# Three of nine deformable-convolution taps computed by TensorE and VectorE, six gathered, in two halves

### What is the reference?

```python
def _L3_conv_ref(x, w1, bn1_g, ..., woff, boff, w2, dcn_b, ..., w3, ...):
    ...
        def _dcn(h, woff, boff, w2, b2):
            off = conv3x3(h, woff) + boff
            o = off[:, :18].reshape(B, 9, 2, H, W)
            mask = jax.nn.sigmoid(off[:, 18:])
            y = o[:, :, 0] + base_y[None]
            x = o[:, :, 1] + base_x[None]
            samp = _bilinear(h, y, x) * mask[:, None]   # 4 corners, zero outside
            out = jnp.einsum('bckhw,ock->bohw', samp, w2.reshape(w2.shape[0], w2.shape[1], 9))
            return out + b2[None, :, None, None]
    h = relu(bn1(conv1x1(x, w1)))       # 32 channels
    h = _dcn(h, woff, boff, w2, dcn_b)
    h = relu(bn2(h))
    h = bn3(conv1x1(h, w3))             # 128 channels
    return relu(h + x)
```

### Which lines change?

Taps 0 to 5 are gathered as before, 48 indirect DMAs, first the 24 of image half 0 and then the 24 of half 1. Taps 6 to 8 are computed without a gather. For each position the nine weights of a span of 8 rows (a hat function of y, times the mask), x and a 0/1 row that names the span are put into columns, transposed on TensorE, copied to SBUF, stored in a DRAM table of 42 rows per half, and read back by DMA broadcast over partitions. ScalarE turns x minus column into a hat function, VectorE multiplies it with the row weights, three products with the transposed image give the sample of each of four spans, VectorE keeps the right span, and one 128-row product sums the spans and convolves. Six such units (3 taps x 2 halves) are interleaved with the patches of the gathers. The closing stages run by halves.

```diff
+KG = 6
+KD = TAPS - KG
+SPAN = 8
...
+HOTS = COLS * KD
+ROWS = HOTS + 4 * KD
+ITEMS = 2 * (KD + 1)
+SETS = 3
...
+        lanes = [G[:, KG * T * 128:KG * T * 128 + 4 * HALF], Y[:].rearrange("p n a b -> p (n a b)")[:, 0:4 * HALF],
+                 work[:, QT * 128 + 384:QT * 128 + 384 + 4 * HALF]]
+        X = [lane[:, 0:HALF] for lane in lanes]
+        M = [lane[:, HALF:3 * HALF] for lane in lanes]
+        hot = [lane[:, 3 * HALF:4 * HALF] for lane in lanes]
...
+        parts = [(0, 0, 2, 0, 4), (0, 2, 4, 0, 4), (0, 4, 6, 0, 4),
+                 (1, 0, 2, 0, 4), (1, 2, 4, 0, 4), (1, 4, 5, 0, 4), (1, 5, 6, 0, 2), (1, 5, 6, 2, 4)]
...
-            sp.wait_ge(S["ob"], 4)
-            sp.dma_start(half_of(out, 0), half_of(res, 0)).then_inc(S["stored"], 16)
-            sp.wait_ge(S["stored"], 16 * 2)
+            def kept(h):
+                sp.wait_ge(S["rows"], h + 2)
+                sp.dma_start(rowmem[h], half_of(rows, h)).then_inc(S["rows_st"], 16)
+            def edge_lane(h):
+                sp.wait_ge(S["rows_st"], 16 * h + 16)
+                at = rowmem[h, 0:HOTS].rearrange("(d j) n -> j d n", j=COLS)
+                for to, j in ((Xp[h], 0), (Mp[h], 1 + SPAN)):
+                    sp.dma_start(to, at[j].unsqueeze(1).to_broadcast([KD, 32, HALF])).then_inc(S[f"edge_dma{h}"], 16)
+            def columns_and_rows(u):
+                h, d = divmod(u, KD)
+                n = u % SETS
+                if u >= SETS:
+                    sp.wait_ge(S["t_ps"], u - SETS + 1)
+                sp.dma_start(X[n], rowmem[h, COLS * d:COLS * d + 1].to_broadcast([128, HALF])).then_inc(S[f"xy_dma{n}"], 16)
+                for c in range(2):
+                    at = COLS * d + 1 + 4 * c
+                    sp.dma_start(half_of(M[n], c), rowmem[h, at:at + 4].unsqueeze(1).to_broadcast([4, 32, HALF])).then_inc(S[f"xy_dma{n}"], 16)
+            def hot_lane(u):
+                h, d = divmod(u, KD)
+                n = u % SETS
+                if u >= SETS:
+                    sp.wait_ge(S["t_ps"], u)
+                at = HOTS + 4 * d
+                sp.dma_start(hot[n], rowmem[h, at:at + 4].unsqueeze(1).to_broadcast([4, 32, HALF])).then_inc(S[f"hot_dma{n}"], 16)
+            def laid_out(h):
+                sp.wait_ge(S["rows"], h + 4)
+                at = half_of(sums_in, h).rearrange("p (t q j) -> p t q j", t=HT, q=4)
+                for quad in range(4):
+                    sp.dma_start(sums[32 * quad:32 * quad + 32, 128 * h:128 * h + 128].rearrange("p (t j) -> p t j", t=HT),
+                                 at[:, :, quad, :]).then_inc(S["laid"], 16)
+            kept(0)
+            edge_lane(0)
+            columns_and_rows(0)
+            hot_lane(0)
+            kept(1)
+            columns_and_rows(1)
+            hot_lane(1)
+            columns_and_rows(2)
+            hot_lane(2)
+            edge_lane(1)
+            columns_and_rows(3)
+            columns_and_rows(4)
+            hot_lane(3)
...
+            pool.wait_ge(S["res"], 2)
+            pool.wait_ge(S["s4a"], 3)
+            g.tensor_copy(image(plain, W), S4[0:32, 0:H, 1:W + 1]).then_inc(S["plain"], 1)
+            g.tensor_copy(edges.rearrange("p (a r x) -> p a r x", a=4, r=4),
+                          S4[0:32, SPAN:H + 1:SPAN, 1:W + 1].unsqueeze(2).to_broadcast([32, 4, 4, W])).then_inc(S["plain"], 1)
             pool.wait_ge(S["table_in"], 16)
-            for n, (k, a, b) in enumerate(parts):
-                if k == 0:
-                    pool.wait_ge(S["ix"], a // HT + 1)
-                for t in range(a, b):
-                    pool.indirect_dma_start(G[:, k, t, :], None, table, bass.IndirectOffsetOnAxis(
-                        ap=ix[:, TAPS * t + k:TAPS * t + k + 1], axis=0)).then_inc(gathered[n], 16)
+            for n, (h, ka, kb, ta, tb) in enumerate(parts):
+                if ka == 0:
+                    pool.wait_ge(S["ix"], h + 1)
+                for k in range(ka, kb):
+                    for t in range(ta, tb):
+                        at = KG * (HT * h + t) + k
+                        pool.indirect_dma_start(gathers[:, h, k, t, :], None, table, bass.IndirectOffsetOnAxis(
+                            ap=ix[:, at:at + 1], axis=0)).then_inc(gathered[n], 16)
...
+            def rows_of(h):
+                pe.wait_ge(S["turn"], h + 1)
+                for t in range(HT):
+                    m = nc.tensor.transpose(bank(h)[0:ROWS, 128 * t:128 * (t + 1)], turn[:, HT * h + t, :], w("ident"))
+                m.then_inc(S["laid_ps"], 1)
+            def tables():
+                pe.wait_ge(S["quads_a"], 2)
+                pe.wait_ge(S["plain"], 2)
+                small = w("ident")[0:32, 0:32]
+                for c in range(2):
+                    for a in range(4):
+                        at = W * (SPAN * a + 4 * c)
+                        nc.tensor.transpose(bank(7)[:, 128 * c + 32 * a:128 * c + 32 * a + 32], plain[:, at:at + 128], small)
+                for a in range(4):
+                    m = nc.tensor.transpose(bank(7)[:, 256 + 32 * a:288 + 32 * a], edges[:, 128 * a:128 * (a + 1)], small)
+                m.then_inc(S["laid_ps"], 1)
+            def sampled(u):
+                h, d = divmod(u, KD)
+                n = u % SETS
+                pe.wait_ge(S["M"], item(u) + 1)
+                if u >= 2:
+                    pe.wait_ge(S["picked"], u - 1)
+                r = slice(32 * d, 32 * d + 32)
+                mm(bank(u % 2), tab[r, 2, :], Mp[h][r], start=True, stop=False)
+                mm(bank(u % 2), tab[:, 0, :], half_of(M[n], 0), start=False, stop=False)
+                mm(bank(u % 2), tab[:, 1, :], half_of(M[n], 1), start=False, stop=True).then_inc(S["t_ps"], 1)
+            def summed(u):
+                h, d = divmod(u, KD)
+                pe.wait_ge(S["picked"], u + 1)
+                m = mm(bank(4 + h)[0:32, :], w("w2K")[:, CB * (KG + d):CB * (KG + d + 1)], hot[u % SETS], start=d == 0, stop=d == KD - 1)
+                if d == KD - 1:
+                    m.then_inc(S["laid_ps"], 1)
+            def dense_taps(h):
+                pe.wait_ge(S["laid"], 64 * h + 64)
+                mm(bank(2 + h)[:, 0:128], w("ident"), sums[:, 128 * h:128 * h + 128], start=False, stop=False, skip_group_check=True)
+            def gathered_taps(n):
+                h, ka, kb, ta, tb = parts[n]
+                pe.wait_ge(S["flip"], n + 1)
+                first, last = n in (0, 3), n in (2, len(parts) - 1)
+                for k in range(ka, kb):
+                    m = mm(bank(2 + h)[:, 32 * ta:32 * tb], w2d[:, k, :], flipped[:, h, k, 32 * ta:32 * tb],
+                           start=first and k == ka, stop=last and k == kb - 1, skip_group_check=True)
+                if last:
+                    m.then_inc(S["conv_ps"], 1)
+            def third(h):
+                pe.wait_ge(S["h3"], h + 1)
+                to = bank(2 + h).rearrange("p (t a j) -> p t a j", t=HT, a=4)
+                for a in range(4):
+                    m = mm(to[:, :, a, :], w3B[:, a, :], h3[:, 128 * h:128 * h + 128], start=True, stop=True)
+                m.then_inc(S["w3_ps"], 1)
+            tables()
             offset_columns(1)
+            rows_of(0)
+            rows_of(1)
+            pe.wait_ge(S["rows"], 1)
+            sampled(0)
+            sampled(1)
+            summed(0)
             pe.wait_ge(S["w2d"], 5)
-            for k in range(TAPS):
-                pe.wait_ge(S["flip"], 2 * k + 2 + (k == TAPS - 1))
-                mm(bank(2)[:, 0:T * CB], w2d[:, k, :], flipped[k], start=k == 0, stop=k == TAPS - 1).then_inc(S["conv_ps"], 1)
-            pe.wait_ge(S["quads_a"], 2)
-            pe.wait_ge(S["quads_v"], 1)
-            pe.wait_ge(S["h3"], 1)
-            for a in range(4):
-                r = slice(32 * a, 32 * a + 32)
-                mm(bank(4 + a)[:, 0:T * CB], w("w3T")[r, :], h3[r, :], start=True, stop=True).then_inc(S["w3_ps"], 1)
+            gathered_taps(0)
+            sampled(2)
+            summed(1)
+            sampled(3)
+            summed(2)
+            gathered_taps(1)
+            sampled(4)
+            summed(3)
+            dense_taps(0)
+            gathered_taps(2)
+            sampled(5)
+            summed(4)
+            gathered_taps(3)
+            summed(5)
+            pe.wait_ge(S["w3B"], 5)
+            third(0)
+            gathered_taps(4)
+            gathered_taps(5)
+            dense_taps(1)
+            gathered_taps(6)
+            gathered_taps(7)
+            third(1)
...
             act.wait_ge(S["off4_ps"], 2)
             a_(half_of(off4, 1), bank(4), ACT.Identity, bias=vec("boff")).then_inc(S["off4"], 1)
-            for h in range(2):
+            def masks(h):
                 act.wait_ge(S["offT"], h + 1)
-                a_(em[:, HT * h:HT * h + HT, :], offT[:, HT * h:HT * h + HT, 18:27], ACT.Sigmoid).then_inc(S["em"], 1)
-            act.wait_ge(S["conv_ps"], TAPS)
```

(234 more changed lines are left out.)

62 lines of the change are left out of this document (35 added, 27 removed).

### Where does the old version spend its time?

How to read it: one execution, slowest core, us unless ns; L and a number is a source line. 1 busy time by engine, 2 the same in 40 slices (tenths; PEclk the granted TensorE clock), 3 DMA queues, 4 the chain that set the end, 5 groups by cost and what they waited for, 6 DMA issues and landing times.

```text
span 247.4 us, 1640 instructions; the slowest of 8 cores (237.9 to 247.4 us)
## 1 busy us (share of the span) xinstructions
PE 130.9 (53%) x527; PEld 84.4 (34%) x527; DVE 107.1 (43%) x257; ACT 55.3 (22%) x112; POOL 82.8 (33%) x100
## 2 busy tenths in 40 slices
PE   0699599999997988896696800110101101101030
PEld 0697477777633624374463500000000000000010
DVE  0673760421688720244679543432343234224420
ACT  2574400211663556134106300000000000000021
POOL 9100000000000000025004067777777777777300
PEclk9999979999998587779979965555555555555555
DMA  7910000000000000000000311112121211112102
GB/s 207 272 45 3 0 1 0 0 3 1 0 0 0 0 3 0 0 0 0 0 0 0 98 33 53 59 54 54 53 52 50 58 55 53 53 53 53 32 0 85
DMA packets 4488, 9.18 MB, mean 37 GB/s; under 512 B 1280, under 2 KB 2432, under 8 KB 4352
## 3 DMA queue, kind: packets, MB, share of 16 engines
q0 software_dynamic: 2304, 4.72, 6.7%
q10 hardware_dynamic: 576, 2.39, 3.1%
q1 hardware_dynamic: 1600, 1.97, 2.7%
HBM read 7.96 MB, written 1.11 MB: 37 GB/s over the span
## 4 chain that ended last, share of the span: by engine, by line
PE 41%; POOL 17%; DVE 16%; issue 15%; DMA 5%; ACT 4%; DVEq 1%; another core or an unknown queue 0%; SPq 0%; ACTq 0%
POOL G L283 17%; PE psum L365 11%; PE psum L293 4%; PE psum L392 4%; PE psum L444 2%; PE psum L436 2%; DMA wa<-in_first 2%; DVE G L1013 2%; PE psum L403 2%; PE psum L299 2%; PE psum L415 2%; DVE work L912 2%; DMA quad_table<-work 1%; PE psum L494 1%; PE psum L457 1%
## 5 line engine op out<-in xcount | busy, mean ns | idle before, releaser
L283 POOL DMA_INDIRECT G<-quad_table,ix x72 | 68.8, 956 | 28.6 <-issue 19.2
L558 PE MATMUL psum<-E,w2d 128*128 128x256 f32 x16 | 9.7, 711 | 74.1 <-issue 48.9
L1013 DVE TENSOR_TENSOR G<-G,wq 128x512 f32<-128x512 f32 (+1 forms) x19 | 12.6, 664 | 55.1 <-DMA G<-quad_table,ix 52.1
L259 POOL TENSOR_TENSOR work<-x 128x256 f32<-128x256 f32 x2 | 1.4, 724 | 102.6 <-DVE x L879 102.6
L558 PEld LDWEIGHTS psum<-E,w2d 128*128 128x128 f32 x16 | 4.0, 311 | 79.3 <-issue 51.9
L365 PE MATMUL psum<-attn,c 128*128 128x512 f32 x108 | 28.3, 425 | 3.1 <-ACT c L613 2.7
L365 PEld LDWEIGHTS psum<-attn,c 128*128 128x128 f32 x108 | 21.5, 201 | 9.3 <-issue 3.4
L712 ACT ACTIVATE kvt<-psum,bnb,bns 128x256 f32<-128x256 f32 x1 | 0.6, 566 | 94.8 <-PE psum L558 94.8
L494 PE MATMUL psum<-xs,identr 128*128 128x512 f32 x46 | 14.9, 470 | 0.0
L494 PEld LDWEIGHTS psum<-xs,identr 128*128 128x128 f32 x46 | 9.9, 220 | 3.1 <-issue 1.0
L846 DVE TENSOR_REDUCE mx<-psum 128x1 f32<-128x1024 f32 x8 | 9.5, 1219 | 2.6 <-PE psum L415 2.6
(11 more groups left out here) (219 smaller groups left out, 235.9 us busy)
## 6 DMA issues: line engine op xcount, KB each, us to landing
G<-quad_table,ix POOLq DMA_INDIRECT x72
wt<-in_rest ACTq DMA_DIRECT2D x1, 1120.0 KB, 12.4
G<-in_convs SPq DMA_DIRECT2D x1, 576.0 KB, 11.5
G<-in_convs ACTq DMA_DIRECT2D x1, 576.0 KB, 13.3
quad_table<-work SPq DMA_DIRECT2D x1, 576.0 KB, 3.7
xin<-in_x SPq DMA_DIRECT2D x1, 512.0 KB, 5.5
wa<-in_first ACTq DMA_DIRECT2D x1, 385.0 KB, 5.7
out_x<-res SPq DMA_DIRECT2D x1, 256.0 KB
```

What stands on the lines that cost most here:

```text
L283: pool.indirect_dma_start(G[:, k, t, :], None, table, bass.IndirectOffsetOnAxis(ap=ix[:, TAPS * t + k:TAPS * t + k + 1], axis=0)).then_inc ...
L558: mm(bank(2)[:, 0:T * CB], w2d[:, k, :], flipped[k], start=k == 0, stop=k == TAPS - 1).then_inc(S["conv_ps"], 1)
L1013: v.tensor_tensor(four, four, wq[:, a:b, k, :].unsqueeze(3).to_broadcast([128, b - a, 4, CB]), ALU.mult).then_inc(S["gw"], 1)
```

### What were the times without the change?

| | |
|---|---|
| median of 3 runs | 251.31 us |
| profiled execution, slowest core: span | 247.4 us |
| PE busy | 130.9 us (53%) |
| DVE busy | 107.1 us (43%) |
| ACT busy | 55.3 us (22%) |
| POOL busy | 82.8 us (33%) |
| HBM read / written | 7.96 / 1.11 MB |

### What was predicted before the run?

From 143 us the kernel was taken as bound by GpSimd issuing gathers: 251.3 - 29.1 (24 gathers fewer) - 1.5 (tail by halves) + 3 (slips) = 223.7 us; predicted 223.5 us, range 217 to 233.

### Faster or slower?

The edit cost 4.7% of the run time.

The changed kernel took 261.49 us (median of 4 runs, 261.07 to 264.70) against 251.53 us before (249.08 to 252.88); the ratio is 1.047, with a 95% interval of 1.038 to 1.055. It is slower, by about 10 us. The profiled execution has a span of 259.3 us on core 5.

A forecast was written before the change was run, and what follows sets the result against it.

The forecast's parts named there:

- the expected 29 us: On GpSimd's path from 143 us: taking away 24 of 72 gathers at 1.21 us each saves 29.1 us.
- the DMA term: Broadcasts beside the gathers: 6.3 MB, some 3300 more packets at 115 ns each, take 24 us; units from about 160 to 190 us.
- The rival: Broadcasts reading the same DRAM rows move at a quarter of the gathers' rate, 96 us; kernel about 260 us; slower: 3%.
- TensorE: Added products beside the gathers: 128x512 at an estimated 1.42 us, four per unit, six units, 34 us.
- VectorE's fixed order: Allowance of 3 us for slips, since VectorE runs everything in one order.
- the gathers start where forecast: On GpSimd: the gathers should still start near 143 us and be issued by about 202 us.
- their step: GpSimd issues gathers one after the other: 0.95 us of work and 0.27 us of issue, 1.21 us each.
- GpSimd's two copies: New copies, 32x1024 and 32x2048, fall into GpSimd's idle 9.48 us before the first gather.
- the order of events that was forecast: Gathers issued by about 202 us; computed units from about 160 to 190 us, the last ten before the last patches.

### Why was the prediction wrong?

The forecast was 223.5 us (217 to 233); the kernel took 261.5 us, 10 us more than before.

- **Main cause.** The broadcasts that feed the three computed taps are limited by the DMA engines, for two reasons. First, most of their access patterns have 4 or 3 as the slowest dimension, so those ran on 4 or 3 of 16 engines: with only them in flight the engines were busy 0.26 at 86 GB/s, and by the shapes about 750 packets of 84 ns, 63 us, queued on the busiest. With the same bytes walked so that all 16 engines work (called the relaid kernel from here on), the kernel took 251.7 us, and with x, the one broadcast that had used all 16, put on 4 engines as well 269.7 us. Second, beside the broadcasts the gathers' packets get long, and they then keep the engines from the broadcasts: without the gathers the changed kernel took 244.5 us, and with all engines and no gathers 219.1 us. Of the expected 29 us 25 did appear on GpSimd, whose last gather was issued at 205 us instead of 230, but 53 us of work then remained where 17 had been. The rows of the last unit waited for free buffers until 215.2 us and landed at 230.1 us.
- **The step that failed** is the DMA term: "6.3 MB of broadcasts in 2 KB packets", priced at 115 ns each over 16 engines, gave 24 us beside the gathers, with the first unit at about 160 us and the last at about 190; the trace has the first unit on TensorE at 179.9 us and the last one done at 243.2. The price of a packet was not too low (84 ns was the median, and 119 ns the mean beside the gathers), and that the edge rows were left out of the 6.3 MB (with them 7.1 MB, 3456 packets) is small. The number of engines was wrong by a factor of four for most of them, which the shapes [4, 32, 512] and [3, 32, 512] in the diff could have told. And I took the two streams as independent: a gathered MB went from 51 to 60 us of engine time, depending on the core, to 129 to 182 us in the changed kernel, and 155 to 171 us with the broadcasts on all engines. With the same gathers left in and the bulk read from SBUF it took 58 to 69 us. The Trainium skill says in "DMA: Bandwidth & Descriptors", section "Issuing engines are not separate DMA queues", that DMAs of all issuers end up on the same 16 engines and interleave there. The traces agree: in the relaid kernel the gathers' queue holds 49.5% of the 16 engines and the broadcasts' queue 47.5%.
- **The rival had the time, and its reason only in small part.** The other side was put down to broadcasts that read the same DRAM rows many times and so move at a quarter of the gathers' rate, about 260 us. The time and the quarter fit, the quarter because four of 16 engines worked. Reading the same rows is not what made the gathers' packets long: with 128 distinct rows per DMA in the relaid kernel a gathered MB still took 134 to 191 us. It does cost the broadcasts something, 62 to 70 us per MB against 53 to 62 with distinct rows. What that is worth in the kernel's time is open: 249.8 us against 251.7, but four cores of that kernel were held up by a wait of up to 18.7 us of another kind, and the other four were some 10 us faster than in the relaid kernel.
- **TensorE** was mis-sized: four products of 1.42 us per unit, 34 us. The 711 ns that this came from are the time of one instruction, and a product of 256 columns is two of them. A product of 512 columns took 2.04 us at the low clock (granted 0.50), a unit some 8 us there and 4 us at the full clock; the 24 products took 41 us. In the kernel after this was partly hidden behind the DMA waits, but it is not free: the last unit ran from 235.0 to 243.2 us.
- **VectorE's fixed order** was given 3 us. It carries the late units to the end: the patches of the second half waited for the last pick and the residual, and took 245.2 to 252.1 us, though their gathers were issued by 205 us. How much of the time the order costs by itself no run shows.
- **What held:** the gathers start where forecast (144.9 us for 143), their step stays near 1.21 us but for five of 1.4 to 2.2 us, and GpSimd's two copies fit into its idle time (the second is 32x512 and took 0.81 us; the forecast had it as 32x2048). With direct DMAs instead of gathers and all engines in use the kernel took 228.4 us, and with the bulk read from SBUF four of the eight cores took 218 to 221 us, with the issue of the gathers as the longest part of the chain that ended last (44.4% of it on core 5). So the order of events that was forecast can appear once the DMAs are out of the way.

### What carries over to other kernels?

Read the outermost dimension of every DMA in a diff, on both sides: here a broadcast written as [4, 32, n] ran on four engines and the same bytes as [32, 4, n] on sixteen, with constants permuted to match, 251.7 us instead of 261.5. In a profile the sign was a DMA share that stood near 4/16 while a queue still held work, and an issuing engine whose DMA instructions lasted 2.5 to 7.5 us. When bulk DMA is to fill idle DMA time beside row gathers, price the two together by a run, not by their separate rates: here each had spare time and together, on all 16 engines, they filled them at 157 GB/s.

### What did the runs show of the hardware that was not expected?

- Bulk reads of DRAM lengthen the packets of indirect gathers of 512-byte rows. The packet records of 160 to 195 us give a median of 187 to 206 ns for a 4 KB gather packet before, 606 to 662 ns in the relaid kernel, and 188 to 219 ns with the bulk from SBUF, over the eight cores.
- Reading one 2 KB DRAM row 128 times in a DMA, or four rows 32 times each, had the same median packet (84 ns) as reading 128 rows, but a higher mean beside the gathers: 126 to 143 ns against 108 to 126 ns.
- With the bulk copied from SBUF the cores 0 to 3 lost some 25 us in every one of six runs, on core 3 in a wait of 19.1 us and one of 7.8 us for TensorE's signal, which came 21 us after the products had ended in the trace. With distinct DRAM rows cores 4 and 5 waited 18.5 and 18.7 us in the same way. It stays unexplained.
